# A gated delta-rule layer on one core: two VectorE multiplies put at the end of a round, and one slice of an output projection put ahead of a wait

## The chip, the cores and the metric

The kernel runs on one core of a Trainium2 chip. Five engines work side by side, each on a queue of its own: TensorE (PE) multiplies matrices, VectorE (DVE) and ScalarE (ACT) work element by element, GpSimd (POOL) does a little elementwise work, and SyncE (SP) issues DMAs. They wait for one another on semaphores. The metric is the device time of one execution in microseconds (us); of three runs the median counts.

## The reference

The program is a decoder of four layers on 16 sequences of 128 tokens with 256 channels, in float32. The change touches one sublayer, the attention of layer 1, a gated delta rule with 16 value heads and 8 key heads of 128 channels:

```python
qkvz = hidden_states @ w_qkvz.T
yc = conv over 4 tokens of (q, k, v), per channel;  yc = silu(yc)
q = q * rsqrt(sum(q * q) + 1e-6);  k = k * rsqrt(sum(k * k) + 1e-6)
beta = sigmoid(b);  g = -exp(A_log) * softplus(a + dt_bias)
def step(S, xs):
    qt, kt, vt, gt, bt = xs
    S = S * exp(gt)
    kv = einsum('bhk,bhkv->bhv', kt, S)
    delta = (vt - kv) * bt
    S = S + einsum('bhk,bhv->bhkv', kt, delta)
    o = einsum('bhk,bhkv->bhv', qt * scale, S)
xf = o * silu(z)
xn = xf * rsqrt(mean(xf * xf) + 1e-6) * norm_weight
x = layernorm(x + xn @ w_out.T)
```

All other sublayers stay as they are.

## The kernel before

The step over 128 tokens is turned into matrix algebra. For each head and sequence the kernel builds a 128 x 128 decay matrix `e`, multiplies it with the products of keys (giving `aT`) and of keys with queries (giving `att`), inverts a triangular system by blocks, and applies the result to the values.

The work goes in 16 rounds, `ROUNDS = 2 * KH`. Round i handles key head i // 2 for one half of the 16 sequences: 16 pairs of value head and sequence, as tiles of 128 x 2048 that are worked on in two halves, h = 0 and 1. The rounds are software-pipelined. While round i solves its system, VectorE already scans and convolves for round i + 1, and TensorE still projects the output of round i - 1. Each engine's instructions stand in the order in which the code writes them, and no scheduler changes it. So each `round_` function is one engine's order of work.

The parts that the change and the prediction name:

- `weigh(i, h)` (DVE, L1671 to L1676) multiplies half h of `e` by the gate beta. It waits for `decay_exp`, an exponential on ScalarE, and is read by `take_products`.
- `normalise(i, u)` (DVE, L1666) scales keys and queries, and `gate(i - 1, h)` (DVE, L1754) multiplies the attention output of the round before, which lies in PSUM, by `z`. It sets the semaphore `gated`.
- `multiply_keys(h)` (PE, L1224; matmuls L1229 and L1232) writes into the same PSUM banks from which `gate` reads, and therefore waits for `gated`. Its result is what `take_products` (DVE, L1687; L1692 and L1693) reads.
- `turn_values(h)` (PE, L1218; L1221) transposes the values, just ahead of `multiply_keys`.
- `solve(i)` (PE, L1294) applies the inverse in three steps. `upper` (L1275) is moved out of PSUM by ScalarE (`u_out`), `across` (L1279) is added to the values by VectorE (`vr_made`, L1818), and `lower` (L1283) is moved out by ScalarE (`w_out`, L1567). `attend` (L1339) then makes the output of the round.
- `previous_out(i, 1, first, stop)` (PE, L1285; matmuls L1249) projects the slices first to stop of the output half 1 of round i - 1. Its slices are strewn between the steps of the solve. The last slice lets `add(i - 1, 1)` (DVE, L1767) go.
- `project` (PE, L1207) is the projection for round i + 1, and `xT1` and `xT2` (DVE, L1806 and L1811) are the last two steps of the block inverse.

Of the kernel before, what the change touches and what calls it, by code (L numbers as in the profile page):

```python
# [996 lines left out]
def layer1_delta(nc, g):  # L997
    with Layer(nc, "l1a") as L:
# [80 lines left out]
        def batch0(i):  # L1079

            return i % 2 * NB
# [117 lines left out]
        def _(pe):  # L1199
# [46 lines left out]
            def project_out(h, first=0, stop=4):  # L1246
                for b in range(first, stop):
                    for r in range(2):
                        mm = MM(unit(h)[:, b * 256:(b + 1) * 256], oT[:, HALF * h + 2 * b + r, :], wo[:, r, :], start=r == 0, stop=r == 1)  # L1249
                if stop == 4:  # L1250
                    mm.then_inc(s["out"], 1)
# [33 lines left out]
            def previous_out(i, h, first=0, stop=4):  # L1285
                if not i:
                    return
                if h == 0:
                    pe.wait_ge(s["wo_scaled"], (i - 1) // 2 + 1)
                if first == 0:  # L1290
                    pe.wait_ge(s["oT_out"], 2 * i - 1 + h)
                project_out(h, first, stop)

            def solve(i):  # L1294

                pe.wait_ge(s["xT2_out"], 2 * i + 1)
                for k in range(3):
                    upper(0, k)
                    upper(2, k)
                upper(0, 3).then_inc(s["u_made"], 1)  # L1300
                upper(2, 3).then_inc(s["u_made"], 1)
                previous_out(i, 1, 0, 2)
                pe.wait_ge(s["xT2_out"], 2 * i + 2)
                pe.wait_ge(s["u_out"], 4 * i + 2)
                for k in range(3):
                    across(0, k)
                    upper(1, k)
                    across(2, k)
                    upper(3, k)
                across(0, 3).then_inc(s["r_made"], 1)  # L1310
                upper(1, 3).then_inc(s["u_made"], 1)
                across(2, 3).then_inc(s["r_made"], 1)
                upper(3, 3).then_inc(s["u_made"], 1)
                previous_out(i, 1, 2, 3)
                pe.wait_ge(s["u_out"], 4 * i + 4)
                pe.wait_ge(s["vr_made"], 4 * i + 2)
                for k in range(3):
                    lower(0, k)
                    across(1, k)
                    lower(2, k)  # L1320
                    across(3, k)
                lower(0, 3).then_inc(s["w_made"], 1)
                across(1, 3).then_inc(s["r_made"], 1)
                lower(2, 3).then_inc(s["w_made"], 1)
                across(3, 3).then_inc(s["r_made"], 1)
# [16 lines left out]
            def round_(i):  # L1342
                more = i + 1 < ROUNDS
                for h in range(2):
                    pe.wait_ge(s["conv_done"], 4 * i + 4)
                    if h == 0:
                        pe.wait_ge(s["norm_ln"], i + 1)
                    elif i > 1:
                        pe.wait_ge(s["added"], 2 * i - 2)
                    turn_values(h)  # L1350
                pe.wait_ge(s["kq_normed"], 2 * i + 2)
                for h in range(2):
                    if i:
                        pe.wait_ge(s["gated"], 2 * i - 1 + h)
                    else:
                        pe.wait_ge(s["gates_out"], 1)
                    multiply_keys(h)
                if more:
                    if i:
                        pe.wait_ge(s["wp_loaded"], 16 * ((i + 1) // 2))  # L1360
                    for u in range(2):
                        pe.wait_ge(s["v_out"], 2 * i + u + 1)
                        project(i + 1, u)
                    for u in range(2, 4):
                        pe.wait_ge(s["att_made"], 2 * i + u - 1)
                        project(i + 1, u)
                if i:
                    for h in range(2):
                        pe.wait_ge(s["normed"], 2 * i - 1 + h)
                        if more:  # L1370
                            pe.wait_ge(s["tap"], 4 * i + 5 + h)
                        else:
                            pe.wait_ge(s["v_out"], 2 * i + h + 1)
                        turn_output(h)
                pe.wait_ge(s["wz_loaded"], 16 * (i // 2) + 16)
                for h in range(2):
                    if more:
                        pe.wait_ge(s["tap"], 4 * i + 7 + h)
                    else:
                        pe.wait_ge(s["att_made"], 2 * i + h + 1)  # L1380
                    gate_project(i, h)

                def next_sums():
                    if not more:
                        return
                    pe.wait_ge(s["squared"], i + 2)
                    if i:
                        pe.wait_ge(s["added"], 2 * i - 1)
                    else:
                        pe.wait_ge(s["tap"], 5)  # L1390
                    sum_squares()

                previous_out(i, 0)
                pe.wait_ge(s["x0_in"], 128 * i + 128)
                pe.wait_ge(s["al_made"], 2 * i + 2)
                pe.wait_ge(s["att_made"], 2 * i + 2)
                pe.wait_ge(s["z_out"], 2 * i + 2)
                if more:
                    pe.wait_ge(s["tap"], 4 * i + 8)
                for n in range(2):  # L1400
                    slot_pairs(4, n, diagonal(al), within(x0)).then_inc(s["e1_made"], 1)
                pe.wait_ge(s["xT0_in"], 128 * i + 128)
                for n in range(2):
                    pe.wait_ge(s["e1_out"], 2 * i + n + 1)
                    slot_pairs(6, n, within(ec), within(xT0)).then_inc(s["xT1_made"], 1)
                if i:
                    next_sums()
                for n in range(2):
                    pe.wait_ge(s["xT1_out"], 2 * i + n + 1)
                    slot_pairs(4, n, within(ec), within(xT1)).then_inc(s["wT_made"], 1)  # L1410
                for n in range(2):
                    pe.wait_ge(s["wT_out"], 2 * i + n + 1)
                    slot_pairs(6, n, within(ec), within(wT)).then_inc(s["xT2_made"], 1)
                if i == 0:
                    next_sums()
                solve(i)
                previous_out(i, 1, 3, 4)
                attend(i, 0, 1)
                solve_last(i)
                attend(i, 1, 3).then_inc(s["o_made"], 1)  # L1420
                attend(i, 2, 3)
                attend(i, 3, 4).then_inc(s["o_made"], 1)
# [186 lines left out]
        def _(v):  # L1609
# [61 lines left out]
            def weigh(i, h):  # L1671
                k, b0 = i // 2, batch0(i)
                t = heads(e, h).rearrange("p (b r) n -> p b r n", r=2)
                now = (beta[:, b0:b0 + 4, :], swapped[:, i % 2])[h][:, :, 2 * k:2 * k + 2]
                v.wait_ge(s["decay_exp"], 2 * i + h + 1)
                V.tensor_tensor(t, t, bc(now, 3, 128), ALU.mult).then_inc(s["e_made"], 1)  # L1676
# [90 lines left out]
            def add(i, h):  # L1767
                v.wait_ge(s["out"], 2 * i + h + 1)
                t = g.x[:, batch0(i) + 4 * h:batch0(i) + 4 * h + 4, :]
                V.tensor_tensor(t, unit(h).rearrange("p (b n) -> p b n", n=D), t, ALU.add).then_inc(s["added"], 1)  # L1770
                if i >= ROUNDS - 2:
                    for b in range(4):
                        dve_stats(v, g, batch0(i) + 4 * h + b, (s["added"], 2 * i + h + 1), s["ln_stats"])

            def round_(i):
                more = i + 1 < ROUNDS
                if i:
                    for u in range(2):
                        normalise(i, u)
                    for h in range(2):  # L1780
                        gate(i - 1, h)
                    weigh(i, 1)
                    v.wait_ge(s["al_made"], 2 * i)
                for h in range(2):
                    v.wait_ge(s["products"], 2 * i + h + 1)
# [25 lines left out]
                    V.tensor_tensor(pairs(xT2[:], n), grouped(3, n), pairs(xT1[:], n), ALU.add).then_inc(s["xT2_out"], 1)  # L1811
                if more:
                    convolve(i + 1, 2, 1)
                    weigh(i + 1, 0)
                for n, q in enumerate((0, 2, 1, 3)):
                    v.wait_ge(s["r_made"], 4 * i + n + 1)
                    now = vt[late(q), 4 * q:4 * q + 4, :]
# [2 lines left out]
                    convolve(i + 1, 2, 2)  # L1820
                if i:
                    add(i - 1, 1)

            v.wait_ge(s["gates_out"], 1)
            V.memset(turned[:, :, 0:1], NEG).then_inc(s["rows_begun"], 1)
# [2583 lines left out]
```

## Time and profile before

| | before |
|---|---|
| time, median of 3 runs | 2423.76 us (2419.15 to 2425.33) |
| time of the profiled execution | 2423.76 us |
| its span in the profile | 2421.9 us |
| TensorE busy | 2062.3 us (85%) |
| VectorE busy | 1856.2 us (77%) |
| ScalarE busy | 1476.3 us (61%) |
| GpSimd busy | 208.8 us (9%) |

The span is the time from the first to the last instruction that the profiler saw, and 1.9 us of the device time lie outside it. The page splits the span into 40 equal slices, with the busy share of each engine in tenths and the clock that TensorE was granted:

```profile
PE   7997447999999999999976589899999996888855
DVE  4776666898889888889867834478888776688697
PEclk9998768999999999999998799999999997999977
```

The changed sublayer fills the slices from the sixth to the twenty-first, about 330 to 1280 us.

### The profile page before, as it was taken

Reading aid. Unit: us, or ns where it says so; the run is one execution under the profiler, and the core shown is the slowest. Engines: PE = TensorE matmul, PEld = TensorE weight load, DVE = VectorE, ACT = ScalarE, POOL = GpSimd, SP = SyncE. Lnnn points to the kernel's source line nnn. Section 1 sums busy time; section 2 is a strip of 40 time slices with the busy share of each in tenths; the row PEclk is TensorE's granted clock in tenths of the full one; section 3 lists DMA queues with packets and bytes.
Section 4 is the critical chain, followed back from the end, with each engine's and each line's share of the span. In section 5 each row is a group of like instructions: output and inputs, shape, how many; then the busy total and the mean of one; then the engine's idle time right before and its main releaser. Section 6 shows DMA issues by size and latency. Waiting matters only on the chain. (4 is left out here: it accounts for less than half of the span.)

```text
span 2421.9 us, 42434 instructions
## 1 busy us (share of the span) xinstructions
PE 2062.3 (85%) x16997; PEld 1526.2 (63%) x17048; DVE 1856.2 (77%) x3357; ACT 1476.3 (61%) x2450; POOL 208.8 (9%) x163
## 2 busy tenths in 40 slices
PE   7997447999999999999976589899999996888855
PEld 4665325776667777777664345788888874555633
DVE  4776666898889888889867834478888776688697
ACT  4664255667767777766736631567777776455355
POOL 0000100001100000000100042000000000100313
PEclk9998768999999999999998799999999997999977
DMA  3000012221212221222116355311000000200001
GB/s 159 2 1 13 13 43 76 74 63 54 66 53 66 57 63 54 70 79 68 36 49 211 121 152 176 115 33 58 23 27 5 6 18 1 81 1 1 16 1 35
DMA packets 165970, 135.71 MB, mean 56 GB/s; under 512 B 118672, under 2 KB 146960, under 8 KB 159120
## 3 DMA queue, kind: packets, MB, share of 16 engines
q1 hardware_dynamic: 161936, 126.58, 16.7%
q0 software_dynamic: 3840, 6.43, 1.3%
q8 instruction: 136, 2.23, 0.4%
q14 instruction: 58, 0.48, 0.1%
HBM read 106.91 MB, written 25.98 MB: 55 GB/s over the span
## 5 line engine op out<-in xcount | busy, mean ns | idle before, releaser
L1628 DVE SCALAR_TENSOR_TENSOR ctx_chan<-l1a_raw,l1a_cw,ctx_chan 128x1024 f32<-128x1024 f32 x192 | 234.1, 1273 | 3.5 <-issue 3.4
L1207 PE MATMUL banks<-x_chan,l1a_wp 128*128 128x512 f32 x512 | 226.2, 600 | 5.2 <-ACT l1a_vt L1522 5.2
L1207 PEld LDWEIGHTS banks<-x_chan,l1a_wp 128*128 128x128 f32 x512 | 96.7, 191 | 127.4 <-issue 121.8
L1249 PE MATMUL banks<-l1a_wo,l1a_oT 128*128 128x256 f32 x512 | 125.2, 388 | 0.0
L3208 PE MATMUL banks<-x_chan,more_weights_ahead 128*128 128x128 f32 x1024 | 123.6, 275 | 1.2 <-ACT l2a_kT L2735 1.2
L3208 PEld LDWEIGHTS banks<-x_chan,more_weights_ahead 128*128 128x128 f32 x1024 | 121.6, 192 | 3.9 <-ACT l2a_kT L2735 2.0
L1194 POOL TENSOR_TENSOR l1a_al<-l1a_aT,l1a_outer 128x1024 f32<-128x1024 f32 x32 | 74.9, 2362 | 499.0 <-DVE l1a_aT L1693 499.0
L2748 ACT ACTIVATE l2a_masked<-l2a_masked,l2a_rowmax 128x128 f32<-128x128 f32 x256 | 98.9, 391 | 28.9 <-DVE l2a_rowmax L2961 28.9
L3244 PE MATMUL banks<-l2a_wo,l2a_oT 128*128 128x256 f32 x512 | 114.5, 382 | 0.0
L1215 PE MATMUL banks<-l1a_wz,x_chan 128*128 128x256 f32 x512 | 113.3, 379 | 0.0
L3244 PEld LDWEIGHTS banks<-l2a_wo,l2a_oT 128*128 128x128 f32 x512 | 96.2, 190 | 14.3 <-issue 1.0
L1249 PEld LDWEIGHTS banks<-l1a_wo,l1a_oT 128*128 128x128 f32 x512 | 93.5, 190 | 18.6 <-issue 7.7
L1215 PEld LDWEIGHTS banks<-l1a_wz,x_chan 128*128 128x128 f32 x512 | 96.4, 191 | 12.9 <-issue 0.5
L1469 ACT ACTIVATE l1a_raw<-banks 128x1024 f32<-128x1024 f32 x64 | 65.5, 1023 | 45.4 <-PE banks L1207 45.4
L1257 PEld LDWEIGHTS banks<-l1a_xT,l1a_ec 64*64 64x64 f32 x2048 | 62.6, 135 | 25.4 <-DVE l1a_xT L1806 11.7
L126 PE MATMUL banks<-ident,x_tok 128*128 128x128 f32 x224 | 42.9, 357 | 40.0 <-ACT x_tok L194 18.0
L1257 PE MATMUL banks<-l1a_xT,l1a_ec 64*64 64x64 f32 x2048 | 66.3, 220 | 11.9 <-ACT l1a_ec L1548 8.6
L1339 PE MATMUL banks<-l1a_uw,l1a_att 128*128 128x128 f32 x512 | 65.0, 281 | 11.4 <-ACT l1a_uw L1567 11.4
L3512 ACT ACTIVATE l3a_probsT<-banks 128x512 f32<-128x512 f32 x64 | 38.1, 595 | 59.4 <-PE banks L3678 59.4
L1567 ACT ACTIVATE l1a_uw<-banks 64x512 f32<-64x512 f32 x64 | 37.8, 591 | 59.7 <-PE banks L1283 58.9
L1684 DVE TENSOR_TENSOR_SCAN l1a_e<-ctx_tok 128x1024 f32<-128x1024 f32 x32 | 71.4, 2270 | 1.2 <-DMA ctx_tok<-l1a_rows_mem 1.2
L1339 PEld LDWEIGHTS banks<-l1a_uw,l1a_att 128*128 128x128 f32 x512 | 61.6, 194 | 16.6 <-ACT l1a_uw L1567 15.8
(650 smaller groups left out, 5402.1 us busy)
## 6 DMA issues: line engine op xcount, KB each, us to landing
l1a_sq<-l1a_norm_mem SPq DMA_DIRECT2D x16, 1024.0 KB, 4.7
ctx_tok<-l1a_rows_mem SPq DMA_DIRECT2D x16, 1024.0 KB, 6.7
l1f_wgu<-in_l1f_wgu_dram SPq DMA_DIRECT2D x4, 1408.0 KB, 10.3
moe_sums<-l1x_zero SPq DMA_DIRECT2D x2, 2176.0 KB, 19.0
ctx_chan<-in_ctxT_dram SPq DMA_DIRECT2D x2, 2048.0 KB, 14.0
l1a_wp<-in_l1a_wp_dram SPq DMA_DIRECT2D x8, 512.0 KB, 5.7
l1f_wgu<-moe_sums SPq DMA_DIRECT2D x8, 512.0 KB, 7.6
x_chan<-in_xT_dram SPq DMA_DIRECT2D x4, 512.0 KB, 5.3
```

Of the source, the lines that this page charges most:

```text
L1194: P.tensor_tensor(heads(al, h), heads(aT, h), bc(outer[:], 1, HALF), ALU.mult).then_inc(s["al_made"], 1)
L1207: mm = MM(projected(i, u)[:, q * 512:(q + 1) * 512], wp[:, c, u * 128:(u + 1) * 128], g.xT[:, c, t0:t0 + 512], start=c == 0, stop=c == 1)
L1215: mm = MM(unit(2 + h)[:, b * 256:(b + 1) * 256], g.xT[:, c, t0:t0 + S], wz[:, c, :], start=c == 0, stop=c == 1)
L1249: mm = MM(unit(h)[:, b * 256:(b + 1) * 256], oT[:, HALF * h + 2 * b + r, :], wo[:, r, :], start=r == 0, stop=r == 1)
L1257: return MM(ps[p0:p0 + 64, bank + k % HALF // 4, t0:t0 + 64], lhsT(p0, k), rhs(p0, k), start=True, stop=True)
L1339: mm = MM(slots(2 + q // 2)[:, k % HALF, :], att[:, k, :], uw[:, k, :], start=True, stop=True)
L1469: A(raw[:, u, :, CONV - 1:], now, ACT.Copy)
L1628: V.scalar_tensor_tensor(t, raw[:, u, :, j:j + S], cw[:, c, j:j + 1], t, ALU.mult, ALU.add).then_inc(s["conv_done" if step == 2 else "conv ...
L1684: V.tensor_tensor_scan(heads(e, h).rearrange("p k n -> p (k n)"), rows[:, h * 1024:(h + 1) * 1024], floor[h], 0.0, ALU.add, ALU.max).then_ ...
L2748: ins = A(probs[:, k, :], masked[:, k, :], ACT.Exp, bias=rowmax[:, k:k + 1], scale=128 ** -0.5, accum_out=rsum[:, k:k + 1])
L3208: mm = mm_(ps[:, 4 + q % 2, k * 128:(k + 1) * 128], wq[:, c, SHARE * q + k, :], g.xT[:, c, tile(i)], start=c == 0, stop=c == 1)
L3244: mm = mm_(ps[:, 6, 0:D], oT[:, h, :], wo[:, h, :], start=h == 0, stop=h == HEADS - 1)
```

## The change

Three instructions' places change. Nothing is added or removed.

```diff
@@ solve, PE
                 upper(3, 3).then_inc(s["u_made"], 1)
-                previous_out(i, 1, 2, 3)
+                previous_out(i, 1, 2, 4)
                 pe.wait_ge(s["u_out"], 4 * i + 4)
                 pe.wait_ge(s["vr_made"], 4 * i + 2)
@@ round_, PE
                 solve(i)
-                previous_out(i, 1, 3, 4)
                 attend(i, 0, 1)
@@ round_, DVE
                     for h in range(2):
                         gate(i - 1, h)
-                    weigh(i, 1)
                     v.wait_ge(s["al_made"], 2 * i)
@@
                 if more:
                     convolve(i + 1, 2, 1)
-                    weigh(i + 1, 0)
                 for n, q in enumerate((0, 2, 1, 3)):
                     v.wait_ge(s["r_made"], 4 * i + n + 1)
@@
                 if i:
                     add(i - 1, 1)
+                if more:
+                    for h in range(2):
+                        weigh(i + 1, h)
```

VectorE's queue where one round ends and the next begins, before. Each row is a line, an operation, its tiles and their shape; `l1a_e` is the decay matrix, `l1a_vt` the values, `l1a_go` the gated output, `banks` is PSUM:

```order
L1628 SCALAR_TENSOR_TENSOR ctx_chan<-l1a_raw,l1a_cw,ctx_chan 128x1024 x2
L1676 TENSOR_TENSOR l1a_e<-l1a_e,l1a_beta 128x1024
L1818 TENSOR_TENSOR l1a_vt<-banks,l1a_vt 64x512 x4
L1628 SCALAR_TENSOR_TENSOR ctx_chan<-l1a_raw,l1a_cw,ctx_chan 128x1024 x2
L1770 TENSOR_TENSOR x_tok<-banks,x_tok 128x1024
L1668 SCALAR_TENSOR_TENSOR ctx_chan<-ctx_chan,l1a_sq 128x1024 x2
L1757 TENSOR_TENSOR l1a_go<-banks,l1a_z 128x1024 x2
L1676 TENSOR_TENSOR l1a_e<-l1a_e,l1a_swapped 128x1024
L1693 TENSOR_TENSOR l1a_aT<-banks,l1a_e 128x1024
L1692 TENSOR_TENSOR l1a_aT<-banks,l1a_e 128x8x2x64
```

The same place now (from here on the changed file's line numbers are one to three lower):

```order
L1627 SCALAR_TENSOR_TENSOR ctx_chan<-l1a_raw,l1a_cw,ctx_chan 128x1024 x2
L1815 TENSOR_TENSOR l1a_vt<-banks,l1a_vt 64x512 x4
L1627 SCALAR_TENSOR_TENSOR ctx_chan<-l1a_raw,l1a_cw,ctx_chan 128x1024 x2
L1769 TENSOR_TENSOR x_tok<-banks,x_tok 128x1024
L1675 TENSOR_TENSOR l1a_e<-l1a_e,l1a_beta 128x1024
L1675 TENSOR_TENSOR l1a_e<-l1a_e,l1a_swapped 128x1024
L1667 SCALAR_TENSOR_TENSOR ctx_chan<-ctx_chan,l1a_sq 128x1024 x2
L1756 TENSOR_TENSOR l1a_go<-banks,l1a_z 128x1024 x2
L1692 TENSOR_TENSOR l1a_aT<-banks,l1a_e 128x1024
L1691 TENSOR_TENSOR l1a_aT<-banks,l1a_e 128x8x2x64
```

The two multiplies of `e` were on either side of the normalise and gate steps; now both stand ahead of them.

TensorE's queue at the end of the solve, before. `l1a_wo` is the output projection's weight, and the last rows of `lower` and `across` stand for 16 that alternate:

```order
L1275 MATMUL banks<-l1a_vt,l1a_xT2 64x128
L1249 MATMUL banks<-l1a_wo,l1a_oT 128x256 x2
...
L1283 MATMUL banks<-l1a_vt,l1a_xT2 64x128
L1279 MATMUL banks<-l1a_uw,l1a_aT 64x128
L1249 MATMUL banks<-l1a_wo,l1a_oT 128x256 x2
L1339 MATMUL banks<-l1a_uw,l1a_att 128x128 x4
```

And now:

```order
L1275 MATMUL banks<-l1a_vt,l1a_xT2 64x128
L1249 MATMUL banks<-l1a_wo,l1a_oT 128x256 x4
...
L1283 MATMUL banks<-l1a_vt,l1a_xT2 64x128
L1279 MATMUL banks<-l1a_uw,l1a_aT 64x128
L1339 MATMUL banks<-l1a_uw,l1a_att 128x128 x4
```

The last two matmuls of the old output's projection went from behind `lower` and `across` to ahead of them, beside the other two.

## Rows read from the trace of the kernel before

**Rows 1.** The stretch of the steady rounds: engines' busy us, TensorE clock share, DMA.

```profile
435.00:1207.00 772.00, 737.62 (x7619) 545.61 (x7618) 684.32 (x798) 547.51 (x616) 70.40 (x35) 1.00 0.22 61
```

**Rows 2.** Waits, 435 to 1207 us: waiter, releaser, us in total, times, longest.

```profile
DVE l1a_xT L1806 <- PE banks L1257: 28.4, 28, 1.8
DVE l1a_vt L1818 <- PE banks L1279: 17.9, 14, 1.3
PE banks L1229 <- DVE l1a_go L1757: 2.4, 14, 0.2
```

**Rows 3.** Timeline of VectorE, one end of round: start, us, instruction, [idle before].

```profile
696.88 1.22 DVE L1676 TENSOR_TENSOR l1a_e<-l1a_e,l1a_beta 128x1024 f32<-128x1024 f32 x1
698.13 1.41 DVE L1818 TENSOR_TENSOR l1a_vt<-banks,l1a_vt 64x512 f32<-64x512 f32 x2
700.82 1.41 DVE L1818 TENSOR_TENSOR l1a_vt<-banks,l1a_vt 64x512 f32<-64x512 f32 x2 [1.28 <-PE banks L1279]
702.16 2.46 DVE L1628 SCALAR_TENSOR_TENSOR ctx_chan<-l1a_raw,l1a_cw,ctx_chan 128x1024 f32<-128x1024 f32 x2
704.54 1.21 DVE L1770 TENSOR_TENSOR x_tok<-banks,x_tok 128x1024 f32<-128x1024 f32 x1
705.68 2.34 DVE L1668 SCALAR_TENSOR_TENSOR ctx_chan<-ctx_chan,l1a_sq 128x1024 f32<-128x1024 f32 x2
707.95 2.34 DVE L1757 TENSOR_TENSOR l1a_go<-banks,l1a_z 128x1024 f32<-128x1024 f32 x2
710.21 1.20 DVE L1676 TENSOR_TENSOR l1a_e<-l1a_e,l1a_swapped 128x1024 f32<-128x1024 f32 x1
711.36 1.23 DVE L1693 TENSOR_TENSOR l1a_aT<-banks,l1a_e 128x1024 f32<-128x1024 f32 x1
```

**Rows 4.** Timeline of TensorE, the same end of round.

```profile
697.68 1.13 PE L1249 MATMUL banks<-l1a_wo,l1a_oT 128*128 128x256 f32 x4
699.69 0.29 PE L1283 MATMUL banks<-l1a_vt,l1a_xT 64*64 64x128 f32 x1 [0.88 <-DVE l1a_vt L1818]
...
700.72 1.13 PE L1249 MATMUL banks<-l1a_wo,l1a_oT 128*128 128x256 f32 x4
701.69 1.05 PE L1339 MATMUL banks<-l1a_uw,l1a_att 128*128 128x128 f32 x8
...
704.44 2.94 PE L1339 MATMUL banks<-l1a_uw,l1a_att 128*128 128x128 f32 x24 [0.68 <-ACT l1a_uw L1567]
707.22 1.91 PE L1221 MATMUL banks<-ident,ctx_chan 128*128 128x128 f32 x16
709.30 1.97 PE L1229 MATMUL banks<-ctx_chan 128*128 128x256 f32 x8 [0.17 <-DVE l1a_go L1757]
```

**Rows 5.** Timeline of ScalarE: it moves `lower` out.

```profile
700.78 1.21 ACT L1567 ACTIVATE l1a_uw<-banks 64x512 f32<-64x512 f32 x2 [1.77 <-PE banks L1283]
703.80 1.21 ACT L1567 ACTIVATE l1a_uw<-banks 64x512 f32<-64x512 f32 x2 [1.81 <-PE banks L1283]
```

**Rows 6.** The end of round 0: VectorE's gate, TensorE's key products.

```profile
427.81 2.35 DVE L1668 SCALAR_TENSOR_TENSOR ctx_chan<-ctx_chan,l1a_sq 128x1024 f32<-128x1024 f32 x2
...
433.84 1.89 PE L1229 MATMUL banks<-ctx_chan 128*128 128x256 f32 x8
```

**Rows 7.** Idle stretches of TensorE and what followed: us, busy us, clock share, DMA.

```profile
410.70:413.40 2.70, 0.00 (x0) 1.00 0.00 0
414.80:418.50 3.70, 1.25 (x14) 0.50 0.00 1
...
685.00:686.70 1.70, 0.00 (x1) 1.00 0.00 0
686.70:690.00 3.30, 3.19 (x76) 1.00 0.00 0
...
1979.50:1982.00 2.50, 0.01 (x1) 0.91 0.00 0
...
2286.10:2288.80 2.70, 0.04 (x1) 0.99 0.00 0
2288.80:2292.10 3.30, 3.19 (x11) 0.50 0.00 0
```

## The prediction

> **What bounds the kernel now.** I read the slices of the page first, to see which part of the span the changed sublayer fills; then the waits inside its steady rounds; then the timelines of VectorE, TensorE and ScalarE at the end of one round, since all three moved instructions stand there; and last TensorE's granted clock around its longer idle stretches.
>
> From 435 to 1207 us the rounds repeat every 55 us. TensorE is busy for 737.6 of 772 us at its full clock of 2.4 GHz (share 1.00 throughout), VectorE for 684.3 us [rows 1]. So neither engine has much room, and the question is where the chain of waits passes from one to the other. The waits answer that [rows 2]. VectorE waits for TensorE at `xT1` (L1806, 28 times, up to 1.8 us), so in the middle of a round TensorE is the later one. And TensorE waits for VectorE's gate at the first key product (L1229 on L1757) 14 times, 0.17 us each. That wait is short but never absent: at the end of each of the 14 round boundaries from 1-2 to 14-15, VectorE is the later one, with no slack. Whatever is put into VectorE's queue ahead of the gate moves the key products, and behind them all of TensorE's next round.
>
> **The PE edit.** Before, TensorE issues two matmul pairs of the old output's slice at 697.68 and then stands until 699.69 for VectorE's `vt` (0.88 us idle) [rows 4]. One such slice takes 0.97 us (700.72 to 701.69). Two of them now end at 697.68 + 2 x 0.97 = 699.62. The wait that they fill is shortened from VectorE's side too: the first multiply of `e` (696.88 to 698.13) no longer stands ahead of `vt`, which can therefore start up to its 1.25 us earlier, whenever `across` is through [rows 3]. So `lower` starts at 699.62 in place of 699.69, a gain of 0.07 us, and the second pair of `vt` additions at 700.75 in place of 700.82. The slice that went away behind `lower` hardly helps either. `attend` needs ScalarE's first move of `lower`, which began at 700.78 and takes half of 1.21 us [rows 5]; 0.07 us earlier it ends at about 701.32, so `attend` starts there and not at 701.69. The rest of the chain to `turn_values` follows: it begins at 706.85 in place of 707.22 and ends at about 708.76. The PE edit thus gains 0.37 us per round for TensorE and 0.07 us for VectorE.
>
> **The DVE edit.** VectorE's busy work is the same, but its order matters. From the second `vt` pair to the gate it has, before, a convolution (702.16), the add (704.54), two normalises (705.68) and then the gate (707.95), back to back with no idle time [rows 3]. Now both multiplies of `e` stand between the add and the normalises. One costs 1.15 us of queue time (710.21 to 711.36), two 2.30 us. Their input, the exponential, is long there, so they add no wait. The gate moves by 2.30 - 0.07 = 2.23 us, from 707.95 to 710.18, and the first key product from 709.30 to 711.53 [rows 3, 4].
>
> What does the removal give back? The first multiply stood ahead of `vt`, in time that is now idle: the next pair of `vt` waits for TensorE anyway (14 times, 1.3 us [rows 2]). The second stood between the gate and `take_products`, but there VectorE would have had to wait for the first key product, which takes 1.9 us behind the gate; so this too becomes idle time. Of 2.30 us moved, 0.07 us come back.
>
> Behind the first key product nothing absorbs the shift. TensorE goes from there through the projections to `xT1`, where VectorE is idle for 1.8 us waiting for it [rows 2], and VectorE's and the DMAs' own work in between starts from the same key products and moves along. So each of the 14 boundaries costs 2.23 us, 31.2 us in all. Boundary 0-1 is free. There is no old output yet, the normalises start at 427.81 [rows 6], the gate would end near 427.81 + 2.30 + 2.27 + 1.2 = 433.6, and the first key product begins at 433.84 in any case. The bounds for the 14 boundaries: at least 1.15 us each (one multiply on the path, if the other were really hidden), 16 us; at most 2.45 us each (two busy times of 1.22 us, no gain), 34 us. I take 2.23, since every step of it is a row of this very stretch.
>
> **The clock.** The shift opens a hole in TensorE's work. `turn_values` ends at 708.76 and the key product begins at 711.53, so it is idle for 2.8 us in every round where it was idle for 0.17 us. The trace has idle stretches of about that length that begin at full clock, and each of the seven between 2.3 and 3.2 us long is followed, or ended, by a fall to 1.2 GHz. Three of them: 2.7 us from 410.7 (half clock from 414.8 on), 2.5 us from 1979.5 (it fell just before the end, share 0.91), 2.7 us from 2286.1 (0.99, then 0.50 for the next 3.3 us although TensorE worked on) [rows 7]. After 1.7 us idle at 685.0, in the loop itself, it did not fall. Our 2.8 us are on the side of the falls. The price of one: at least 3.3 us at half the clock with the engine busy, so 1.65 us of work lost [rows 7], and it falls on the key products and the first projections, where TensorE is the later one. A fall isn't certain each time, since in the rows it comes at a different distance from the idle stretch. I take 11 of 14, at 1.65 us 18.2 us. The bounds: no fall at all, 0; a fall in each round that lasts twice as long, 14 x 3.3 = 46 us.
>
> The Trainium skill (TensorE: Matmul & The Clock Gate, "HAM oscillation") warns only of idle gaps longer than these 2.8 us. By that rule the clock would stay and the sum would stop at 2455.0 us; the rows of this trace speak for the other.
>
> **The sum.** The profiled execution took 2423.76 us (span 2421.9 and 1.9 us around it), which is also the median of the three runs. 2423.8 + 31.2 + 18.2 = 2473.2 us, 2.0% slower.
>
> **The rivals.**
>
> First, the gate moves but the clock holds. For it speaks that TensorE works for some 5 us with short holes on either side of the idle stretch, and that the loop has been at full clock for 770 us; against it the three rows above. It gives 2423.8 + 31.2 = 2455.0 us.
>
> Second, the clock falls every round and stays low longer, because another hole, the one ahead of `attend` (0.7 us) and the one at L1567 (0.68 us), lies shortly ahead of the big one. In round 0 it stayed low well past 418.5 through such holes [rows 7]. With two low stretches' worth each it gives 2423.8 + 31.2 + 46 = 2501 us.
>
> Third, the other side: TensorE is the only bound, and VectorE has room enough. VectorE is idle for 88 of 772 us [rows 1], about 6 us per round, more than the two multiplies. If the wait of L1229 were for something else, and the gate had slack of 2.3 us or more, the multiplies would fill idle time and the 0.37 us from the solve would remain: 14 x 0.37 = 5 us, so 2418.6 us. It decides from the point where the gate ends by 708.9 or earlier in the old trace. Against it stands that it ends at 709.1 and TensorE starts 0.17 us after its own queue was empty.
>
> Fourth, only one of the two multiplies reaches the path (the 1.15 us bound), and the hole of 1.7 us is too short for the clock: 2423.8 + 16 = 2440 us. It needs the queue between `vt` and gate to have idle time, and the rows show none.
>
> **How the numbers follow.** Forecast (falls in most rounds) 0.62; the clock holds 0.18; low for longer 0.10; half of it hidden 0.05; TensorE the only bound 0.05. The predicted time is 2473 us. The forecast's own range, from 7 falls to 14 of 1.9 us, is 2466 to 2482 us; to reach the case in which the clock holds, and part of the way to the longer falls, I give 2450 to 2488 us. A change of 0.3% (7 us) is about what a measurement of this kernel can tell from none. Faster by more has 0.02, within it 0.05 (the third rival and what is left of the fourth), slower 0.93.
>
> **What would show each step.** In the profile of the changed kernel, VectorE's timeline should show 9.43 us from the start of the second `vt` pair to the start of the gate (L1756), where it was 7.13. TensorE's idle time ahead of the first key product should be 2.8 us, 14 times, with the gate as its releaser. VectorE should be idle for about 0.8 us before the first `vt` pair and about 1 us before `take_products`. The waits at `xT1` should be there still at 1.8 us or more. The granted clock over the steady rounds should be near 0.95 and not 1.00. It would be wrong if the key products were released by something else, if the rounds came every 55 us as before, or, for the second term, if the clock stayed at 1.00.

## The result and the profile after

The changed kernel is slower: 2461.28 us in the median of four runs (2459.49 to 2462.42), against 2423.76 us (2419.15 to 2425.33) for the kernel before on the same chip. The ratio is 1.0158, 95% interval 1.0140 to 1.0176. In a second comparison it took 2465.53 us against 2424.94 us, ratio 1.0169 (1.0153 to 1.0185). The forecast was 2473 us, with a range from 2450 to 2488 us. Three executions (one of the kernel before, at 2623.85 us, and one each of two kernels below) fell into a slower state, and every time and ratio here goes by the other executions.

The profiled execution took 2465.55 us, with a span of 2463.7 us. The page's head shows the same work in more time. First the busy times, then TensorE and its granted clock in 40 slices:

```profile
span 2463.7 us, 42434 instructions
PE 2075.8 (84%) x16997; PEld 1535.4 (62%) x17048; DVE 1856.5 (75%) x3357; ACT 1475.9 (60%) x2450; POOL 211.4 (9%) x163
...
PE   7997447999999999999976689899999996788864
PEclk8998668999999999999997889999999997899977
```

The slices are too coarse for what happened. The stretch of the steady rounds, in the columns of [rows 1] but 33 us longer, shows the clock at 0.99 where it was 1.00, and the waits there show who waits for whom:

```profile
435.00:1240.00 805.00, 744.45 (x7585) 548.54 (x7584) 678.47 (x793) 548.77 (x616) 72.65 (x35) 0.99 0.21 59
...
PE banks L1229 <- DVE l1a_go L1756: 33.8, 13, 2.6
DVE l1a_vt L1815 <- PE banks L1279: 33.5, 28, 1.6
DVE l1a_xT L1804 <- PE banks L1257: 28.4, 28, 1.8
```

The key products' wait for the gate has grown from 0.17 to 2.60 us each time (2.4 us in 14 waits in [rows 2]; here 33.8 in 13, since the fourteenth stands just outside the stretch). VectorE's wait at `xT1` is the same as before, 28.4 us. So TensorE is still the later one in the middle of a round, and nothing of the shift was absorbed there. VectorE's wait before `vt` now occurs 28 times in place of 14: the time in which the first multiply stood has become idle.

VectorE's timeline at one end of round, in the columns of [rows 3]:

```profile
710.47 1.41 DVE L1815 TENSOR_TENSOR l1a_vt<-banks,l1a_vt 64x512 f32<-64x512 f32 x2 [0.80 <-PE banks L1279]
713.47 1.41 DVE L1815 TENSOR_TENSOR l1a_vt<-banks,l1a_vt 64x512 f32<-64x512 f32 x2 [1.59 <-PE banks L1279]
714.80 2.46 DVE L1627 SCALAR_TENSOR_TENSOR ctx_chan<-l1a_raw,l1a_cw,ctx_chan 128x1024 f32<-128x1024 f32 x2
717.19 1.21 DVE L1769 TENSOR_TENSOR x_tok<-banks,x_tok 128x1024 f32<-128x1024 f32 x1
718.32 1.21 DVE L1675 TENSOR_TENSOR l1a_e<-l1a_e,l1a_beta 128x1024 f32<-128x1024 f32 x1
719.45 1.21 DVE L1675 TENSOR_TENSOR l1a_e<-l1a_e,l1a_swapped 128x1024 f32<-128x1024 f32 x1
720.59 2.34 DVE L1667 SCALAR_TENSOR_TENSOR ctx_chan<-ctx_chan,l1a_sq 128x1024 f32<-128x1024 f32 x2
722.86 2.33 DVE L1756 TENSOR_TENSOR l1a_go<-banks,l1a_z 128x1024 f32<-128x1024 f32 x2
727.70 1.23 DVE L1692 TENSOR_TENSOR l1a_aT<-banks,l1a_e 128x1024 f32<-128x1024 f32 x1 [2.50 <-issue]
...
784.79 1.23 DVE L1692 TENSOR_TENSOR l1a_aT<-banks,l1a_e 128x1024 f32<-128x1024 f32 x1 [1.07 <-issue]
```

From the second `vt` pair to the gate it is 722.86 - 713.47 = 9.39 us, and it was 7.13 us [rows 3]. The two multiplies take 2.27 us of queue time. VectorE's idle time moved to two places where it helps nobody: 0.80 us ahead of the first `vt` pair, and ahead of `take_products` 2.50 us at this boundary, where the clock is slow, and 1.07 us at the next one, where it is not (784.79).

TensorE's timeline at four boundaries, in the columns of [rows 4], and below it the clock over 3.3 us behind the second and 3.4 us behind the third of these key products, in the columns of [rows 1]:

```profile
719.70 1.91 PE L1221 MATMUL banks<-ident,ctx_chan 128*128 128x128 f32 x16
724.21 3.39 PE L1229 MATMUL banks<-ctx_chan 128*128 128x256 f32 x8 [2.60 <-DVE l1a_go L1756]
...
782.74 1.96 PE L1229 MATMUL banks<-ctx_chan 128*128 128x256 f32 x8 [2.60 <-DVE l1a_go L1756]
...
839.76 3.64 PE L1229 MATMUL banks<-ctx_chan 128*128 128x256 f32 x8 [2.60 <-DVE l1a_go L1756]
...
898.54 1.97 PE L1229 MATMUL banks<-ctx_chan 128*128 128x256 f32 x8 [2.60 <-DVE l1a_go L1756]
...
783.00:786.30 3.30, 3.30 (x24) 2.21 (x23) 1.94 (x2) 3.25 (x4) 0.13 (x1) 1.00 0.00 0
839.80:843.20 3.40, 3.40 (x8) 2.45 (x8) 0.94 (x1) 3.35 (x4) 0.00 (x0) 0.51 0.00 0
```

All four waits are 2.60 us, but the eight matmuls behind them take 1.97 us at some boundaries and 3.4 to 3.6 us at others. Where they are slow, the clock is at 1.2 GHz (0.51 over 3.4 us, against 1.00 behind 782.74). The distance to the next key products is 57.02 us from 782.74 and 58.78 us from 839.76. Before, it was 54.8 to 55.0 us in most rounds.

For all comparisons below one number is used: the time from the first key product of round 1 to that of round 15, that is, over 14 rounds. The rest of the program is the same in all kernels and scatters by some 5 us from run to run, more than some effects. Its ends before and after:

```profile
433.84 1.89 PE L1229 MATMUL banks<-ctx_chan 128*128 128x256 f32 x8
1205.46 1.97 PE L1229 MATMUL banks<-ctx_chan 128*128 128x256 f32 x8 [0.17 <-DVE l1a_go L1757]
```

```profile
435.31 1.89 PE L1229 MATMUL banks<-ctx_chan 128*128 128x256 f32 x8
1246.76 1.97 PE L1229 MATMUL banks<-ctx_chan 128*128 128x256 f32 x8 [2.60 <-DVE l1a_go L1756]
```

That is 771.62 us before and 811.45 us after, 39.8 us more, of the 41.8 us by which the span grew.

### The profile page after: what moved, and what is told of

It is laid out like the page before. It is cut to its first block and busy times, and to the rows that moved or that the text cites. A ratio compares the mean times of both kernels' runs of the same rounds, so it can differ in the third digit from the quotient of the medians.

```text
span 2463.7 us, 42434 instructions
## 1 busy us (share of the span) xinstructions
PE 2075.8 (84%) x16997; PEld 1535.4 (62%) x17048; DVE 1856.5 (75%) x3357; ACT 1475.9 (60%) x2450; POOL 211.4 (9%) x163
## 3 DMA queue, kind: packets, MB, share of 16 engines
q1 hardware_dynamic: 161936, 126.58, 16.3%
q8 instruction: 136, 2.23, 0.4%
## 5 line engine op out<-in xcount | busy, mean ns | idle before, releaser
L1498 ACT ACTIVATE l1a_oT<-l1a_go 128x1024 f32<-128x1024 f32 x32 | 33.8, 1057 | 98.1 <-DVE l1a_go L1756 97.7
L1815 DVE TENSOR_TENSOR l1a_vt<-banks,l1a_vt 64x512 f32<-64x512 f32 x64 | 44.0, 688 | 48.2 <-PE banks L1279 47.2
L126 PE MATMUL banks<-ident,x_tok 128*128 128x128 f32 x224 | 41.8, 350 | 40.3 <-ACT x_tok L194 18.0
```

The costliest lines, as they stand in the source:

```text
L1815: V.tensor_tensor(now, quarter(q)[late(q)], now, ALU.add).then_inc(s["vr_made"], 1)
```

## The experiments

The theory: the two multiplies ahead of the gate cost 2.2 us per boundary, and the rest is TensorE's clock, which falls in some of the idle stretches that this opens. The main rival for the rest: a second wait of fixed length. A "fall" here is a change of the granted clock from full to half that the trace records in an idle stretch ahead of the key products or within 2 us behind their start.

| kernel | time, us | ratio to before (95%) | 14 rounds, us | idle ahead of the key products, us | falls in 14 |
|---|---|---|---|---|---|
| before | 2423.76 | | 771.62 | 0.17 | 0 |
| after | 2461.28 | 1.0158 (1.0140 to 1.0176) | 811.45 | 2.60 | 7 |
| after, again | 2465.53 | 1.0169 (1.0153 to 1.0185) | 811.38 | 2.60 | 6 |
| idle time filled, 16 transposes | 2454.80 | 1.0133 (1.0116 to 1.0150) | 802.45 | 0.85 | 0 |
| filled, 4 transposes | 2464.6 (one run) | | 810.80 | 2.16 | 6 |
| one operation more | 2495.69 | 1.0296 (1.0272 to 1.0321) | 840.78 | 3.73 | 13 |
| second multiply only | 2437.09 | 1.0056 (1.0041 to 1.0070) | 787.91 | 1.47 | 0 |
| DVE edit only | 2460.60 | 1.0155 (1.0135 to 1.0176) | 810.60 | 2.44 | 8 |
| PE edit only | 2425.18 | 1.0005 (0.9992 to 1.0017) | 771.92 | 0.33 | 0 |
| both multiplies behind the gate | 2431.13 | 1.0018 (1.0005 to 1.0031) | 774.61 | 0.33 | 0 |
| first multiply early | 2421.94 | 0.9982 (0.9967 to 0.9997) | 766.61 | 0.17 | 0 |
| the same with the PE edit | 2426.28 | 1.0003 (0.9988 to 1.0018) | 770.46 | 0.33 | 0 |

**The changed kernel again.** No edit.

> The changed kernel once more, for a second profile and to stand beside the others. Theory: the gate comes 2.2 us later at each of 14 boundaries (31 us), and the rest is the clock, which fell at 7 of 14 boundaries in the first profile at up to 1.7 us each. Then the number of falls may differ from run to run while the 2.2 us stay: 2455 to 2470 us, about 37 us over the kernel before. Rival: the rest beyond 31 us is a fixed wait; then the second profile shows the same sum without the falls.

The 14 rounds took 811.38 us, with 6 falls in place of 7, and partly at other boundaries. The sum is nearly the same, so this run alone does not tell a clock term from a fixed wait. The next one does.

**The idle time filled.**

```diff
                         pe.wait_ge(s["added"], 2 * i - 2)
+                    if h == 1 and i > 1:
+                        for _ in range(2):
+                            for k in range(HALF):
+                                slot = HALF + k
+                                nc.tensor.transpose(slots(1)[:, k, :], conv[:, 2 + slot % 2, slot // 2 * S:(slot // 2 + 1) * S], g.ident[:])
                     turn_values(h)
```

> The changed kernel with 16 transposes repeated ahead of the second half's value transposes, in TensorE's idle stretch ahead of the key products (rounds 2 to 15); the results are the same values written again. The idle stretch shrinks from 2.60 to about 0.8 us, and the gate does not move. Theory (gate shift plus clock): no falls in the steady rounds, granted clock 1.00, the 31 us of the gate stay: 2455 us, 5 to 11 us less than the changed kernel, although TensorE does 25 us more work. Rival (no clock term, the rest is another wait): the same as the changed kernel, 2461 us, or more.

TensorE's timeline of this kernel at one boundary: the added transposes (L1354) stand where it was idle.

```profile
710.33 1.91 PE L1354 MATMUL banks<-ident,ctx_chan 128*128 128x128 f32 x16
712.08 1.04 PE L1221 MATMUL banks<-ident,ctx_chan 128*128 128x128 f32 x8
713.97 1.96 PE L1229 MATMUL banks<-ctx_chan 128*128 128x256 f32 x8 [0.85 <-DVE l1a_go L1761]
```

The ends of its 14 rounds:

```profile
428.36 1.89 PE L1229 MATMUL banks<-ctx_chan 128*128 128x256 f32 x8
1230.81 1.97 PE L1229 MATMUL banks<-ctx_chan 128*128 128x256 f32 x8 [0.86 <-DVE l1a_go L1761]
```

With 14 x 1.75 us more work in TensorE's queue the kernel became faster than the changed one: 2454.8 us, and 802.45 us over the 14 rounds, 9.0 us less. There were no falls. The fixed wait is ruled out. It also splits the sum: 802.45 - 771.62 = 30.8 us belong to the gate, 2.20 us per boundary in the mean. They are not spread evenly. Round by round the distance between key products grew by 2.1 to 2.5 us in 13 rounds and by only 0.9 us in one, the round from 653.08 to 709.30 of the kernel before. That round contains the idle stretch of 1.7 us at 685.0 [rows 7], and in the filled kernel it has shrunk to 0.42 us.

**The second multiply only.** The first is put back ahead of `vt`, the PE edit stays.

```diff
                     convolve(i + 1, 2, 1)
+                    weigh(i + 1, 0)
...
                 if more:
-                    for h in range(2):
-                        weigh(i + 1, h)
+                    weigh(i + 1, 1)
```

> The changed kernel with the first multiply (half 0) back ahead of the vt additions; only the second stands behind the add. Theory: one multiply on the path, 1.14 us at 14 boundaries = 16 us, TensorE idle for 1.5 us ahead of the key products, too short for a fall: 2440 us. Rival 1 (only the sum of both passes a threshold of slack): no change from before, 2424 us. Rival 2 (the clock falls with a 1.5 us hole as well): 2445 to 2452 us.

The wait for the gate is 1.47 us each time (20.5 us in 14), with no falls:

```profile
PE banks L1229 <- DVE l1a_go L1756: 20.5, 14, 1.5
```

The 14 rounds take 787.91 us, 16.3 us more than before (16 were expected). The measured time is 12.2 us more, 3 us less than expected, which is within the scatter of the rest of the program. One multiply ahead of the gate costs its queue time once and nothing else, and there is no threshold of slack below which it would be free.

**The PE edit only.**

```diff
-                previous_out(i, 1, 2, 3)
+                previous_out(i, 1, 2, 4)
...
                 solve(i)
-                previous_out(i, 1, 3, 4)
                 attend(i, 0, 1)
```

> Only the PE edit: the last slice of the old output goes ahead of the wait. Theory: lower starts as before or later, since the first vt pair still stands behind the multiply of e and ends at the same time, while two slices take 1.94 us against the 2.0 us until then: 0.0 to 0.1 us per round gained, 2423 to 2425 us. Rival (TensorE is the bound, 0.37 us per round): 2419 us.

No change: 1.0005, and 771.92 us over the 14 rounds. The rival in which TensorE alone is the bound would have given 5 us. TensorE does come to the key products 0.16 us earlier (it waits 0.33 us there in place of 0.17), and waits it off again.

**The DVE edit only.** The multiplies as in the change, the projection slices as before.

> Only the DVE edit; the PE order as before. Theory: vt starts 0.3 us earlier, lower too, and the gate moves by 2.30 - 0.33 = 1.95 us where the whole change moves it by 2.2; TensorE's idle stretch is 2.5 us, and the clock falls at 5 to 7 boundaries: 14 x 1.97 + 8 = 36 us, 807 us between the key products, 2460 us. Rival (the two edits don't touch each other): 811 us as with the whole change.

The idle stretch is 2.44 us (2.5 expected). The 14 rounds take 810.60 us, not the 807 of the theory. But there were 8 falls in place of the 5 to 7 assumed, and in the early rounds the distances without a fall are 56.7 to 56.9 us, which is 0.2 us less than with the whole change. From the start of the last projection slice to `lower` it takes 2.01 us in the kernel before (697.68 to 699.69), 1.64 us with the DVE edit alone (702.88 to 704.52) and 1.92 us with both (710.38 to 712.30). So the PE edit, which alone is neutral, costs 0.2 us per round beside the DVE edit, for it fills the very wait that the DVE edit shortens. This run hides that behind one or two falls more, and behind the idle stretch of 1.7 us in the middle of one round, which it has like the kernel before and the two profiles of the whole change have not. The time alone would have spoken for the rival.

**Both multiplies behind the gate.** The changed kernel, with `weigh(i, 0)` and `weigh(i, 1)` right after `gate(i - 1, h)`.

> The changed kernel with both multiplies behind the gate in place of ahead of it. Theory: what costs is only the place ahead of the gate. Behind it VectorE waits for the key products anyway, 1.2 us of the 2.3 are hidden there and the rest in the waits at the second half of the products and at xT1: 2424 us, TensorE idle 0.1 to 0.3 us ahead of the key products, no falls. Rival (VectorE's second half of the products becomes late and everything behind it): 1.1 us per round, 2440 us.

VectorE's timeline of this kernel at one boundary:

```profile
703.36 2.34 DVE L1756 TENSOR_TENSOR l1a_go<-banks,l1a_z 128x1024 f32<-128x1024 f32 x2
705.63 1.21 DVE L1675 TENSOR_TENSOR l1a_e<-l1a_e,l1a_beta 128x1024 f32<-128x1024 f32 x1
706.76 1.21 DVE L1675 TENSOR_TENSOR l1a_e<-l1a_e,l1a_swapped 128x1024 f32<-128x1024 f32 x1
707.89 1.21 DVE L1692 TENSOR_TENSOR l1a_aT<-banks,l1a_e 128x1024 f32<-128x1024 f32 x1
709.03 1.21 DVE L1691 TENSOR_TENSOR l1a_aT<-banks,l1a_e 128x1024 f32<-128x1024 f32 x1
```

The same two multiplies behind the gate cost 3.0 us over the 14 rounds, against 30.8 us ahead of it. Only their place differs. But they are not quite free, as the 2424 us expected had it: the measured time is 2431.13 us, ratio 1.0018 (1.0005 to 1.0031), with 2425.14 us for the kernel before beside it. `take_products` now follows without idle time, and the block inverse starts 0.3 us later behind the key products in the mean of the rounds.

**One operation more.** A maximum over a constant tile, 1.14 us, behind the two multiplies.

```diff
                     for h in range(2):
                         weigh(i + 1, h)
+                    if i:
+                        V.tensor_reduce(spare[:, 8 * i:8 * i + 8], floor[0]..., AX.X, ALU.max)
```

> The changed kernel with one more VectorE operation of 1.14 us (a maximum over a constant tile, used by nobody) ahead of the gate: TensorE's idle stretch ahead of the key products is 3.7 us. Theory: the gate costs 14 x 1.14 = 16 us more, and with the longer idle stretch the clock falls at nearly all boundaries and not at 6 or 7: 12 to 14 falls at about 1.5 us, 10 us more: 2488 us, about 838 us between the key products. Rival (the number of falls doesn't depend on the length): 16 us more, 2478 us, 828 us.

```profile
435.00:1270.00 835.00, 755.58 (x7590) 555.23 (x7588) 696.60 (x809) 543.62 (x611) 72.14 (x35) 0.97 0.20 57
```

The idle stretches are 3.73 us, 13 of 14 brought a fall, the clock's share is 0.97 over the rounds, and the 14 rounds take 840.78 us (838 expected; the time is 2495.69 us, 8 us above the 2488 expected). Four of the 13 low stretches lasted twice as long as the others, which none did behind the shorter idle stretches: the longer low clock of the prediction's second rival does occur here. The number of falls depends on the length.

**Filled with 4 transposes.**

> As the filled kernel, but with 4 transposes in place of 16, so that the idle stretch ahead of the key products is 2.1 us. The idle stretches so far: none of 0.9 or 1.5 us was followed by a fall, 6 or 7 of 14 of 2.6 us, 13 of 14 of 3.7 us. If the number grows steadily with the length, about 3 of 14 here: 807 us between the key products of round 1 and round 15. If there is a sharp limit between 1.5 and 2.6 us, either none (802 us) or 6 to 7 (811 us).

With idle stretches of 2.16 us there were 6 falls and 810.80 us. Between 2.2 and 2.6 us the number hardly changes, and between 1.5 and 2.2 us it goes from 0 to 6. That is what the sharp limit gave (6 to 7) and not the 3 of a steady growth. It is one run with 14 stretches, though, and a limit alone does not explain why the number doubles again from 2.6 to 3.7 us.

**The first multiply early.** From the kernel before.

```diff
                 if i:
                     add(i - 1, 0)
+                if more:
+                    weigh(i + 1, 0)
                 for n in range(2):
                     v.wait_ge(s["xT1_made"], 2 * i + n + 1)
...
                     convolve(i + 1, 2, 1)
-                    weigh(i + 1, 0)
```

> The kernel before with the first multiply (half 0) moved forward, behind the add of the old output's first half and ahead of xT1, where VectorE stands idle for 1.8 us waiting for TensorE; PE order as before. Theory: it is hidden there, vt starts 0.3 us earlier, and so do lower, the gate and the key products: 14 x 0.3 us = 4 to 5 us faster, 2420 us; from the key products of round 1 to those of round 15 it takes 767 us in place of 771.6. Rival (VectorE has no free time worth using, or its delay at xT1 costs as much): 2425 us.

VectorE's timeline of this kernel:

```profile
678.15 1.22 DVE L1676 TENSOR_TENSOR l1a_e<-l1a_e,l1a_beta 128x1024 f32<-128x1024 f32 x1
680.02 0.69 DVE L1808 TENSOR_TENSOR l1a_xT<-banks,l1a_xT 128x512 f32<-128x512 f32 x1 [0.66 <-PE banks L1257]
```

The ends of its 14 rounds:

```profile
427.31 1.89 PE L1229 MATMUL banks<-ctx_chan 128*128 128x256 f32 x8
1193.92 1.97 PE L1229 MATMUL banks<-ctx_chan 128*128 128x256 f32 x8 [0.17 <-DVE l1a_go L1757]
```

The multiply lies in the wait for `xT1`, of which 0.66 us are left. The 14 rounds take 766.61 us, 5.0 us less than before (767 expected), and the kernel is faster than the ones before and after the change: 2421.94 us, ratio to the kernel before 0.9982 (0.9967 to 0.9997). This is a small gain whose interval just excludes 1.

**The same with the PE edit.**

> The same with the PE edit of the changed kernel. Theory: the two slices ahead of the wait take 1.9 us and lower starts when they end, whatever VectorE gains, so most of the 0.3 us is lost: 0.05 us per round, 2424 us, 771 us between the key products. Rival (the edits add up): 2419 us.

770.46 us: of the 5.0 us the PE edit takes 3.8 back. Two slices ahead of the wait keep TensorE busy beyond the point at which VectorE is now done.

## Why the prediction came out as it did

**The place and the size of the gate's shift: right.** The forecast was 14 boundaries at 2.23 us, 31.2 us. Measured were 30.8 us (filled kernel), and in the early rounds a distance without a fall of 57.0 to 57.1 us where it was 54.7 to 54.9. In most rounds the shift is nearer to 2.3 than to 2.2 us; the sum still fits because one round lost an idle stretch that the prediction did not consider. The boundary 0-1 was free, as forecast. The views that carried this were the short but never absent wait in [rows 2] and the row of back-to-back instructions in [rows 3]. A wait of 0.17 us looks negligible, but it says that there is no slack.

**Nothing absorbed it: right.** The wait at `xT1` stayed at 28.4 us in the sum.

**The PE edit: right in its effect, a little off in its size.** TensorE was to come 0.37 us earlier to the key products, so that the idle stretch is 2.8 us. It came about 0.2 us earlier and the stretch is 2.60 us (2.44 us without the PE edit). `attend` did start earlier by 0.3 us, but its group took 1.09 us from start to start (714.07 to the `lower` matmuls behind it at 715.16) in place of 0.98 us (701.69 to 702.67), and the sum had left that step unchanged. Neither number reached the end time.

**The clock: the mechanism right, the term mis-sized.** This is the step that failed. The prediction took 11 falls of 14 at 1.65 us, 18.2 us. There were 7 and 6, and against the filled kernel they cost 9.0 us, 1.3 to 1.5 us each. The number of falls is what was too high. It rested on a handful of idle stretches in other parts of the program that had all been followed by a fall. These were too few, and what surrounds them differs. The price of a single fall was about right: in the first profile the distances behind one are 58.5 to 58.9 us (59.2 in the last round), 1.4 to 1.8 us above the 57.0 to 57.1 of the rounds without. Round by round against the filled kernel it is 1.1 to 1.8 us, since there the later rounds take up to 57.8 us without any fall, which is why the sum shows less.

The granted clock over the rounds was to be near 0.95 and is 0.99. Here the prediction did not follow its own sum: 11 falls of 3.3 us at half the clock lose 18 us of 805, which is 0.98.

With 31 us for the gate and 9 for the clock the sum would have been 2464 us, against measured 2461 and 2465 us. The measured times lie in the stated range, but below the forecast's own range of 2466 to 2482 us, and the 2461 us of the first comparison are nearer to the 2455 us of the first rival, in which the clock holds, than to 2473. So the time did not decide between the two. The falls in the profiles and the filled kernel did.

**The rule on idle gaps.** The Trainium skill, TensorE: Matmul & The Clock Gate, section "HAM oscillation", warns of longer idle gaps than these. The runs show falls with 2.16 us (6 of 14), 2.44 us (8) and 2.60 us (7 and 6). Here the measurement decides: shorter gaps than that section warns of bring the clock down too, though not each time.

**What stays open.** Which boundaries get a fall and which don't. In the second profile of the changed kernel it was every other one from the second to the twelfth of the 14; the idle stretch is 2.60 us at all of them. What decides was not tried.

## What to carry to other kernels

Before an instruction is moved within one engine's queue, look at who waits for that engine next. A wait of 0.2 us that occurs in every round marks a place without slack, and everything put ahead of it costs its full queue time, while the same instructions behind it were nearly free (3 us in place of 31). The idle time to use is the one ahead of which the engine waits for another with room to spare (here 1.8 us at `xT1`), and two edits that fill or shorten the same wait should be tried alone and together. Where an edit opens an idle stretch of 2 us or more in TensorE's work, count a lower clock behind it as well. Below that it depends on the place. The 1.5 us ahead of the key products brought no fall, and neither did the 1.7 us at 685.0, but elsewhere in the kernel before a stretch of 1.7 us was followed by one, 0.9 us behind its end, though TensorE had worked for 4.0 of the 4.5 us ahead of it (columns of [rows 7]):

```profile
179.00:183.50 4.50, 3.98 (x73) 1.00 0.01 4
183.50:185.20 1.70, 0.00 (x0) 1.00 0.00 0
...
186.10:189.40 3.30, 2.09 (x12) 0.50 0.00 0
```

## What the runs showed of the hardware

More work made the program faster. Sixteen transposes per round that repeat a result, 1.75 us each time, put into an idle stretch of TensorE that the change had opened, kept the clock at 2.4 GHz over the 14 rounds and saved 9.0 us of them. No fall followed the 28 idle stretches of 0.85 and 1.47 us ahead of the key products, 6 followed 14 of 2.16 us, 8 followed 14 of 2.44 us, 13 followed 28 of 2.60 us, and 13 followed 14 of 3.73 us.
